# Moving the four constant-row transfers of the attention stacks from the sync engine's queue to ScalarE's

### Which function is being tuned?

```python
x = x + _L0_attn_a_ref(_layernorm(x), ...)      # retention, 2 layers
x = x + _L0_ffn_ref(_layernorm(x), gate_w, w1, w3, w2)
x = x + _L0_attn_b_ref(_layernorm(x), Wq, Wk, Wv, Wo, bo)
x = x + _L0_ffn_ref(_layernorm(x), gate_w, w1, w3, w2)

# _L0_ffn_ref
expert_weights, expert_indices = jax.lax.top_k(softmax(x @ gate_w), 2)
for i in range(E):
    wi = jnp.where(expert_indices == i, expert_weights, 0.0).sum(-1)
    h = silu(x @ w1[i]) * (x @ w3[i])
    out = out + (h @ w2[i]) * wi[..., None]

# _L0_attn_b_ref
scores = jnp.einsum('bhqk,bhsk->bhqs', q, k) * scale
out = softmax(where(causal, scores, -inf)) @ v
```

### What does the change do?

SP no longer runs `stack_constants`; the load of `bo` stays where it was. ScalarE issues the four transfers on its own DMA queue, one each after `gate(k)` of the tiles 2, 6, 10 and 14 of the first experts. Ahead of the first it waits for the fills, for the scatters of the rows, and for the split of the weights, whose staging area the stacks share. The two waits for `stack_fill` before the attention are unchanged.

```diff
@@ SP, experts(m)
                     w2_load(n, expert[n])
                     if (m, n) == (0, 2):
-                        stack_constants()
                         sp.dma_start(bo[:, :], a_bo.partition_broadcast(P)).then_inc(in_att, 16)
@@ SP
-            def stack_constants():
-
-                sp.wait_ge(filled, 3)
-                for b in range(2):
-                    for stack, fill in ((qst, zeros), (kst, ones)):
-                        sp.dma_start(stack[KQ:KS, b, :].rearrange("r (h n) -> r h n", h=H),
-                                     fill.unsqueeze(1).to_broadcast([KS - KQ, H, L])).then_inc(stack_fill, 16)
@@ ScalarE
+            def stack_constants(i):
+
+                stack, fill = ((qst, zeros), (kst, ones))[i % 2]
+                if i == 0:
+                    act.wait_ge(filled, 3)
+                    act.wait_ge(rows_out, 16 * PICKS * NT)
+                    act.wait_ge(w_lo, E)
+                act.dma_start(stack[KQ:KS, i // 2, :].rearrange("r (h n) -> r h n", h=H),
+                              fill.unsqueeze(1).to_broadcast([KS - KQ, H, L])).then_inc(stack_fill, 16)
@@ ScalarE, experts(m)
                     gate(k)
+                    if m == 0 and k % 4 == 2 and k // 4 < 4:
+                        stack_constants(k // 4)
```

### What did one profiled run look like?

One profiled execution on the slowest core, in us unless ns is written; L12 is line 12 of the kernel. 1 busy time (PEld: TensorE's weight loads), 2 busy tenths in 40 slices (PEclk: granted clock), 3 DMA queues, 4 the chain that ended last, 5 costly groups with the idle time before them and its releaser, 6 DMA issues.

```text
span 860.9 us, 19286 instructions
## 1 busy us (share of the span) xinstructions
PE 646.4 (75%) x6492; PEld 448.3 (52%) x6492; DVE 593.6 (69%) x1760; ACT 371.7 (43%) x642; POOL 288.5 (34%) x554
## 2 busy tenths in 40 slices
PE   2867999999794135999726779898899971699990
PEld 1434645666464125999712334444444531599990
DVE  2684689766977733888665786677778635487874
ACT  2436577565343211444232346565465641344430
POOL 0131365545332732555503000110413132246550
PEclk9887999999996557999955598999999995799995
DMA  9300991000000127555337122311322000355545
GB/s 301 128 1 2 198 200 30 2 2 2 1 8 19 62 68 167 147 163 170 112 111 179 31 49 57 81 44 42 106 58 55 2 26 16 105 162 154 168 140 152
DMA packets 98568, 75.75 MB, mean 88 GB/s; under 512 B 8060, under 2 KB 90812, under 8 KB 98332
## 3 DMA queue, kind: packets, MB, share of 16 engines
q1 hardware_dynamic: 92872, 63.10, 29.5%
q0 software_dynamic: 4544, 9.38, 3.2%
q10 hardware_dynamic: 1056, 2.04, 0.7%
HBM read 49.32 MB, written 23.20 MB: 84 GB/s over the span
## 4 chain that ended last, share of the span: by engine, by line
PE 56%; DVE 16%; issue 9%; DMA 7%; ACT 6%; POOL 3%; SPq 3%; DVEq 0%; ACTq 0%; POOLq 0%
PE PC L2107 7%; PE PA L2097 5%; PE PB L2097 5%; DVE rmax L1435 4%; PE P L2190 4%; PE PC L2010 4%; PE PA L2150 3%; PE P L2030 3%; PE PA L2148 3%; POOL rows_dram L778 3%; PE PA L1988 2%; PE P L2039 2%; DMA ffn_w<-in_w 2%; PE P L1912 2%; PE PC L2173 2%
## 5 line engine op out<-in xcount | busy, mean ns | idle before, releaser
L1435 DVE TENSOR_REDUCE rmax<-PA 128x1 f32<-128x512 f32 (+3 forms) x256 | 120.0, 488 | 50.4 <-PE PA L2150 43.7
L790 POOL DMA_INDIRECT outs_dram<-va,ids x78 | 81.0, 1039 | 105.4 <-DVE va L1371 97.6
L2107 PE MATMUL PC<-ffn_w,pm 128*128 128x128 f32 x624 | 88.1, 285 | 12.5 <-DMA ffn_w<-in_w 12.2
L2150 PE MATMUL PA<-kst,qst 96*128 96x512 bf16 (+3 forms) x256 | 84.4, 335 | 0.0
L2107 PEld LDWEIGHTS PC<-ffn_w,pm 128*128 128x128 f32 x624 | 76.9, 194 | 14.0 <-DMA ffn_w<-in_w 13.6
L1741 ACT ACTIVATE kv_b<-P 128x256 f16<-128x256 f16 x78 | 29.9, 383 | 121.6 <-PE P L2086 121.6
L2148 PE MATMUL PA<-mqb,idb 128*128 128x128 bf16 x256 | 60.6, 238 | 25.1 <-DVE rmax L1435 17.5
L1361 DVE SCALAR_TENSOR_TENSOR pm<-PB,invb,decay 128x512 f32<-128x512 f32 x78 | 58.5, 750 | 20.7 <-ACT decay L1749 12.8
L2148 PEld LDWEIGHTS PA<-mqb,idb 128*128 128x128 bf16 x256 | 25.5, 99 | 87.5 <-DVE rmax L1435 49.0
L2097 PE MATMUL PA<-kv_b,pm 128*128 128x128 f16 x936 | 68.1, 225 | 0.0
L2097 PE MATMUL PB<-kv_b,pm 128*128 128x128 f16 x936 | 66.9, 223 | 0.0
(11 more groups left out here) (271 smaller groups left out, 1475.6 us busy)
## 6 DMA issues: line engine op xcount, KB each, us to landing
ffn_w<-in_w SPq DMA_DIRECT2D x78, 256.0 KB
rows_dram<-wall SPq DMA_DIRECT2D x1, 8385.0 KB, 47.3
proj_w<-rows_dram SPq DMA_DIRECT2D x78, 65.0 KB, 1.9
qst<-parts_dram SPq DMA_DIRECT2D x48, 96.0 KB
kst<-parts_dram SPq DMA_DIRECT2D x48, 96.0 KB
parts_dram<-qkp SPq DMA_DIRECT2D x16, 256.0 KB, 2.7
qst<-in_w SPq DMA_DIRECT2D x8, 256.0 KB, 5.8
kst<-in_w SPq DMA_DIRECT2D x8, 256.0 KB, 7.0
```

The source lines that it names most:

```text
L790: nc.gpsimd.indirect_dma_start(out=outs_dram, out_offset=bass.IndirectOffsetOnAxis(ap=ids[:, k % YB:k % YB + 1], axis=0), in_=ysb[:, k % Y ...
L1435: nc.vector.tensor_reduce(rmax[:, i, h % HG:h % HG + 1], PA[:, n % 2, 0:(i + 1) * P], AX_X, ALU.max).then_inc(pair_sb[n % 2], 1)
L2107: ins = mm(PC[:, k % 2, 0:D], eT[:, k % 2, f, :], w2b[k % WB2][:, f, :], start=f == 0, stop=f == FB - 1)
L2150: mm(bank[:, 0:w], qst[0:KS, s % 2, o + i * P:o + w], kst[0:KS, s % 2, o:o + w], start=False, stop=True, skip_group_check=True).then_inc(p ...
```

### How long did it take before?

| | |
|---|---|
| median of three runs | 858.31 us |
| profiled execution, its own time | 862.67 us |
| its span | 860.9 us |
| busy: PE, VectorE, ScalarE, GpSimd | 75%, 69%, 43%, 34% |
| mean granted TensorE clock | 0.874 of full speed |
| chain that ended last: PE, VectorE, DMA | 56%, 16%, 7% |
| PE waiting for `ffn_w` at L2107, its longest wait | 10.3 us |

### Faster or slower?

The edit hardly moved the run time (-0.41%).

The kernel after takes 856.6 us, the median of 20 runs (851.26 to 861.4), beside 859.96 us for the kernel before in the same comparison (20 runs, 856.56 to 863.74). The ratio is 0.9959, with a 95% interval of 0.9939 to 0.9978: about 3.5 us less (3.4 by the medians), clear of noise, and between a quarter and a third of the 12.1 us forecast.

A forecast was written before the change was run, and what follows sets the result against it. TensorE was taken to set the pace in the first experts, 2.40 us a tile, except for one hole. 858.3 us before, less 12.9 for the hole, is 845.4; plus 0.8 for small stalls, 846.2 us, range 842.5 to 851.0.

The forecast's parts named there:

- The big hole: TensorE's 10.27 us idle in the first experts until 339.15 us, then half-clock products; removing it was to save 12.9 us.
- The step that failed: First experts' w2 loads: some 6 us from buffer release to use, about 3 to land, so a 2 us transfer mostly fits.
- 0.8 us for all stalls: Allowance added to the forecast time for small stalls in the first experts with the four transfers moved to ScalarE.
- The average: Four tiles, 9.6 us, carry 1.9 MB: 200 GB/s against about 160 before, while the kernel reaches 300 elsewhere.
- The way to the other side: Each of four transfers makes a w2 load late, TensorE stops and loses its clock: 3.5 us each, 14 in all, about 859.5.
- ScalarE: Four added DMA issues of about 1 us cost nothing, as it idles 0.99 us before its next copy.

### Why was the prediction wrong?

- **Main cause.** The big hole went, as forecast: with the four constant-row transfers out of the sync engine's way, the 12.9 us that TensorE lost at the fourth to sixth tile of the first experts are no longer lost there. But 8.1 us came back as four smaller holes, one after each transfer, because each transfer made one load of the second weight matrix (w2) land late: 4.2, 1.25, 1.5 and 1.1 us. What is left is 4.8 us by this account, 4.4 in the stage (110.2 to 105.8 us) and 3.5 in the ratio of the times (0.9959). That the smaller holes are the give-back is shown from two sides. With the transfers cut into 16 pieces of 96 KB, one a tile, the losses fell to 1.7 us and the ratio to 0.9871 (0.9833 to 0.9909); with the rows loaded four tiles ahead instead of five, so that the w2 loads are issued earlier, they fell to 2.2 us and the ratio to 0.9891 (0.9850 to 0.9933). The same change of the row loads on the kernel before brought nothing in the time (1.0023). The kernel after stands at 0.9959 (0.9939 to 0.9978).

- **The step that failed** is the one on the w2 loads: "some 6 us from its buffer's release to its use", "about 3" to land, "so a transfer of about 2 us ahead of it mostly fits", with 0.8 us for all stalls, which came to 8.1. Both sides of that comparison were mis-sized.
  - *The time that a load has.* The 6 us (6.1 in the trace) run from the release of the buffer, but the sync engine issues the load 1.6 to 2.5 us after that. In its program order the load stands behind the loading of a later tile's rows, which waits until GpSimd has written the numbers of an older tile (16.6 us of such waits in the stage, the most of any wait inside it on that queue). The four late loads were issued only 4.0, 3.6, 4.2 and 4.5 us before their turn.
  - *The time that a load takes.* These four took 6.6, 4.9, 5.7 and 5.5 us from issue to use. The 3 us were read from the first tile, with no transfer of constant rows beside it. The packets of each 384 KB transfer add up to 2.0 us if shared out over all 16 DMA engines, as forecast, which is 2.7 us on the 12 that such a transfer seems to use (see the end), and they are spread over 3.2 to 4.6 us, and the late loads were used 0.95 to 2.2 us after the last of them.
  - *One late part of a load.* At the second transfer most of the lateness was that of one part: 15 of the load's 16 parts had landed by 349.40 us, the last at 350.42, and it was used at 350.47, 1.25 us late. Such a last part, 0.6 to 2.2 us behind the others, also stands at loads with no transfer near (at 377.47 us in the kernel before, after 376.25), where it costs nothing as the load still has time. It also made what was left with the rows four tiles ahead (at the second transfer) and with the 16 pieces. Now and then a 16 KB packet of the instruction queue holds a DMA engine for 0.9 to 2.2 us (from 345.01 to 346.35 us in the kernel after, where the last part of another load landed at 346.36). That may be the reason; the records do not name the engine, so it is not shown.

- **The average was no guide.** The forecast put 200 GB/s over the four tiles of a transfer and argued from that that there is room; measured were 179 GB/s from 326 to 372 us. There is room: cut into pieces, the same bytes pass nearly free, with 190 GB/s and a DMA share of 0.72 from 326 to 346 us. But at the first and third transfer of the kernel after the share is near or above 1 (1.09 from 330 to 336 us, 0.98 from 356 to 360; a packet is counted where it starts, so a short stretch can go above 1). At the second it is only 0.76, and the load was late even so, mostly by its one late part. (In the lines: start and end of the stretch, length, busy time of PE, PEld, DVE, ACT and POOL, granted clock, DMA share, GB/s.)

```profile
330.00:336.00 6.00, 3.54 (x50) 3.35 (x48) 3.25 (x8) 1.76 (x3) 2.66 (x4) 0.96 1.09 212
...
345.00:349.00 4.00, 4.00 (x62) 3.98 (x62) 2.88 (x7) 1.65 (x4) 1.65 (x3) 1.00 0.76 173
...
356.00:360.00 4.00, 2.64 (x36) 2.46 (x36) 2.88 (x7) 1.07 (x2) 1.84 (x4) 1.00 0.98 219
```

- **The way to the other side** that the prediction named, a late w2 load and a lost clock at each of the four transfers at 3.5 us each, was the right mechanism and the wrong weight. A load was late at all four; only the first hole (2.46 us idle) took the clock down, for 1.6 us more, and the others of about 1 us left it at full speed. So the price was 8.1 us, not 14, and the sign of the change held.

- **ScalarE** was judged rightly: the forecast had four issues of about 1 us on it cost nothing. They took 0.8 to 1.45 us, and the next copy of a tile behind each started after 0.99 us of idle time, as elsewhere. Its queue brings little in itself: with all four issued from it back to back the ratio was 0.9971 (0.9940 to 1.0002), and with the sync engine issuing them spread, each directly behind a w2 load, it was 0.9914 (0.9877 to 0.9951), at least as good as the change. The Trainium skill, "DMA: Bandwidth & Descriptors", section "Rules for kernel authors", says that transfers spread over the issuing engines run on the same 16 DMA engines and interleave, and that only issue time is saved. These runs agree, with 10.5 us lost from ScalarE's queue against 12.9 from the sync engine's.

- **The place among the loads** moved more than the queue did. With the sync engine issuing each transfer directly ahead of a w2 load instead of directly behind one, the later holes grew from between 0.5 and 0.65 us to between 1.4 and 1.6 us, the stage from 102.3 to 106.4 us, and the ratio from 0.9914 to 1.0012 (0.9984 to 1.0039).

- **Still open.** That last kernel's stage is 3.8 us shorter than that of before in its one trace, but its time is not. The kernel before with its rows four tiles ahead, measured in the same comparison, is off the same way (stage 1.5 us shorter, ratio 1.0023), while the four kernels of the other comparison (rows four tiles ahead, 16 pieces, all four at once from ScalarE, spread behind the loads), on another chip, gained in time what they gained in the stage to within 2 us. What sets the two comparisons apart is not known. How far the holes vary from run to run was not traced either. The kernel after ranges over 10 us (851.26 to 861.4), the one before over 7, and outside the stage, where none of the edits moves any work, the eight traces differ by 7.0 us ahead of it and by 5.4 us behind it.

- **The big hole** was read as the transfers filling the DMA engines. They didn't: from 328 to 338 us of the kernel before the DMA share was 0.76 (the line stands at the end). The sum did not rest on this.

### What carries over to other kernels?

When a transfer is moved out of a load stream's way, ask of the loads that remain how long they have from issue to use, by the issue rows and not by the release of their buffer, and compare that with what they take while the transfer is in flight; a mean rate below the peak says nothing about it. A background copy is best cut so small that one piece delays a load by less than its slack: the same 1.5 MB cost 12.9 us as one burst, 8.1 as four transfers and 1.7 as sixteen. Where it can't be cut, put it directly behind the load that it must not delay, or issue the loads earlier.

### What did the runs show of the hardware?

- The SBUF-to-SBUF packets cost somewhat more time a byte than the loads from DRAM beside them. The queue table after, from 326 to 372 us (packets, MB, share of 16 engines), has 17.6% of 46 us for 1.57 MB, or 5.2 us a MB, against 49.4% for 5.59 MB, or 4.1. In the packets' own records the 1 KB packets of the constant rows took 84 ns at the median and the 512-byte packets from DRAM 27 ns; cut into 16 transfers the same 1 KB packets took 56 ns. So a good part of the 84 ns is what is in flight beside them, and not the packet itself.

```profile
q1 hardware_dynamic: 11418, 5.59, 49.4%
q10 hardware_dynamic: 1584, 1.57, 17.6%
```

- A backlog of these transfers did not fill the DMA engines: in the hole before, from 328 to 338 us, the share stood at 0.76, while the second to fourth transfer were worked off until 336.7 us. Transfers of 24 rows on 12 of the 16 engines are the likely reason. The Trainium skill, "DMA: Bandwidth & Descriptors", section "Why a DMA increments its semaphore by 16 and not by 1", says that a transfer uses the largest number of engines, up to 16, that divides the slowest dimension of its source and of its destination. For 24 rows that is 12 engines, and 12 of 16 is 0.75. The traces agree in three places. The share is 0.76. The 1584 packets of ScalarE's queue (q10 above) are 1536 of 1 KB and 48 of 4 bytes, 12 to a transfer, where a load of 128 rows has 16 of 4 bytes, one for each step of its semaphore; with 16 pieces there were 1728, of them 192 of 4 bytes, again 12 to a transfer. And with all four transfers issued back to back from ScalarE's queue, four of the 16 parts of a w2 load issued at 327.05 us landed from 330.3 to 330.9 us and the other twelve only from 336.7 to 339.7. No run here changed the number of rows.

```profile
328.00:338.00 10.00, 0.88 (x16) 0.70 (x13) 1.91 (x5) 0.69 (x1) 1.32 (x2) 0.81 0.76 166
```
